# A two-layer graph network on one core: offsets loaded whole, waits carried by the operations or dropped, and one transfer each for types, steps and masks

### What is the reference?

```
h = relu(layernorm(x))                                  # layer 0: relational attention, 8 relations, 4 heads of 64
feat_all = einsum('ni,rhid->rnhd', h, conv_weights)
el = sum(feat_all[type, src] * attn_l[type]);  er = sum(feat_all[type, dst] * attn_r[type])
e = leaky_relu(el + er, 0.2)
ex = exp(e - segment_max(e, dst)[dst]);  alpha = ex / segment_sum(ex, dst)[dst]
x = x + segment_sum(alpha * feat_all[type, src], dst) + bias0
h = relu(layernorm(x))                                  # layer 1: relational convolution
W = einsum('rb,bio->rio', comp, basis)
agg = segment_sum(einsum('ni,rio->nro', h, W)[src, type], dst)
x = x + layernorm(gelu(agg + h @ loop_w + bias1 + h)) * gamma + beta
```

### What was edited?

The two shifted reads of the masks' chain are computed on PE, as a product with a shifted identity plus a product that brings the word from the neighbouring column (two new 128x128 matrices with one entry each, kept in `MX` and `ZR` until those are needed) and a product with a row that holds the border value. The six masks are turned by one transpose on PE, copied by DVE four times over into `MR`, and written to `maskd` by one transfer of 48 rows. For a full group one transfer reads all masks (before: six), one the types (before: four), one the steps (before: four). On SP the loads of group 1's targets and types come behind the masks and steps of group 0. The offsets of the blocks are kept one to a word. In `add` the wait for the addition before stands on the operation itself. Waits that other waits imply are left out on DVE, ACT and PE, and layer 0's fetches count on one semaphore for each slot. `ident` is the middle of a matrix of 130 columns, so that its rows start 4 bytes in.

```diff
-        ident = sb("ident", [128, 128])
+        IDX = sb("IDX", [128, 130])
+        before, ident, after = IDX[:, 0:128], IDX[:, 1:129], IDX[:, 2:130]
...
+            if layer == 0:
+                return d_fe[g % 2][0], sum(16 * GROUPS[i][1] for i in range(g % 2, g + 1, 2))
...
-                sp.wait_ge(s_minus, 1)
-                sp.dma_start(lastd[0:1].rearrange("(a b) -> a b", a=1), MK[0:1, 0, 0:1]).then_inc(d_last, 16)
-                sp.wait_ge(s_m, 1)
-                sp.dma_start(by_chunk(lastd[1:1 + KT * 128]), MB[:, 1, :]).then_inc(d_last, 16)
                 sp.wait_ge(s_m, 2)
                 sp.dma_start(qd.rearrange("(t p) e -> p t e", p=128), TK[:, :, 0:127]).then_inc(d_qd, 16)
-                sp.wait_ge(d_last, 32)
-                sp.dma_start(MB[:, 2, :], by_chunk(lastd[0:KT * 128])).then_inc(d_prev, 16)
...
-                sp.dma_start(by_chunk(contd[0:KT * 128]), MA[:, 4, :]).then_inc(d_cont, 16)
...
-                sp.dma_start(MB[:, 3, :], by_chunk(contd[1:1 + KT * 128])).then_inc(d_next, 16)
-                sp.wait_ge(s_m, 4)
-                for i in range(6):
-                    sp.dma_start(by_chunk(maskd[i]), MA[:, i, :]).then_inc(d_mk, 16)
+                sp.wait_ge(s_mr, 1)
+                sp.dma_start(maskd.rearrange("i t g h k -> (i t) (g h k)"), OHZ[0:48, 7360:7872]).then_inc(d_mk, 16)
...
-                    for a in range(-(-n // 8)):
-                        w = min(8, n - 8 * a)
-                        sp.dma_start(TY[32 * a:32 * a + 32, g % 2, 0:128 * w],
...
+                    a = -(-n // 8)
+                    sp.dma_start(TY[0:32 * a, g % 2, 0:128 * n // a],
+                                 typ[k0:k0 + n, :].rearrange("(a k) e -> a (k e)", a=a).unsqueeze(1).to_broadcast([a, 32, 128 * n // a])
+                                 ).then_inc(d_ty[g % 2], 16)
...
+                    w = 4 if n == G else 1
+                    for h in range(0, 4, w):
+                        sp.dma_start(MK[:, :, n * h:n * h + n * w],
+                                     maskd[:, g // 4, g % 4, h:h + w, 0:n].rearrange("(o i) h k -> o i (h k)", o=1)).then_inc(d_gm, 16)
...
-                    for h in range(4):
-                        sp.dma_start(QQ[n * h:n * h + n, 1:128], qd[k0:k0 + n, :]).then_inc(d_gq, 16)
+                    sp.dma_start(QQ[0:4 * n, 1:128],
+                                 qd[k0:k0 + n, :].unsqueeze(0).to_broadcast([4, n, 127])).then_inc(d_gq, 16)
...
                 load_types(0)
-                load_targets(1)
-                load_types(1)
-                sp.wait_ge(d_mk, 96)
+                sp.wait_ge(d_mk, 16)
                 load_masks(0)
                 sp.wait_ge(d_qd, 16)
                 load_steps(0)
+                load_targets(1)
+                load_types(1)
...
-            pool.memset(ident[:, :], 0.0).then_inc(*o.of())
+            pool.memset(IDX[:, :], 0.0).then_inc(*o.of())
+            pool.memset(MX[:, :], 0.0).then_inc(*o.of())
+            pool.memset(ZR[:, :], 0.0).then_inc(*o.of())
...
+            pool.affine_select(out=MX[:, :], in_=MX[:, :], compare_op=ALU.not_equal, fill=1.0,
+                               base=-127, pattern=[[-1, 128]], channel_multiplier=1).then_inc(*o.of())
...
-                dv.tensor_scalar(b260[:, :], b32[:, 1:64:2], 16, None, ALU.logical_shift_left).then_inc(*o.of())
-                dv.wait_ge(*o.last())
-                dv.tensor_tensor(b260[:, :], b260[:, :], b32[:, 0:64:2], ALU.bitwise_or).then_inc(*o.of())
+                dv.tensor_scalar(b260[:, :], bkt[:, 0:128:2], float(ROW0), None, ALU.mult).then_inc(*o.of())
...
-                dv.wait_ge(d_prev, 16)
+                dv.wait_ge(s_dp, 1)
...
-                dv.wait_ge(d_next, 16)
+                dv.wait_ge(s_nx, 1)
...
+                dv.wait_ge(s_mt, 1)
+                dv.tensor_copy(MR, PB[5][0:48, 384:512].rearrange("p (g k) -> p g k", g=4).unsqueeze(2)
+                               .to_broadcast([48, 4, 4, G])).then_inc(*o.of(s_mr))
...
-                for i, v in enumerate(h for t in two for h in (t & 65535, t >> 16)):
-                    places[k0 // 2 + i] = nc.s_assert_within(dv.snap(v), 0, top, skip_runtime_bounds_check_because=
...
+                for i, v in enumerate(at):
+                    places[k0 // 2 + i] = v
...
                 a = ACC[:, bass.ds(places[i], width)]
+                previous = o.last()
                 dv.wait_ge(s_pair, done + i + 1)
-                dv.wait_ge(*o.last())
-                dv.tensor_tensor(a, a, PB[banks[(done + i) % 3]][:, 0:width], ALU.add).then_inc(*o.of(s_add))
+                dv.tensor_tensor(a, a, PB[banks[(done + i) % 3]][:, 0:width], ALU.add).wait_op(*previous, "sem-ge").then_inc(*o.of(s_add))
...
-                if g:
-                    dv.wait_ge(s_et, g)
                 dv.wait_ge(*o.last())
...
+            pe.wait_ge(s_m, 1)
+            dl, co, no, none = MB[:, 1, :], MA[:, 4, :], MK[0:1, 0, 0:KT], MK[0:1, 1, 0:KT]
+            pe.matmul(PB[5][:, 256:256 + KT], before, dl, start=True, stop=False)
+            pe.matmul(PB[5][:, 257:256 + KT], MX[:, :], dl[:, 0:KT - 1], start=False, stop=False)
+            pe.matmul(PB[5][:, 256:256 + KT], ident[0:1, :], no, start=False, stop=True).then_inc(s_dp, 1)
+            pe.wait_ge(s_m, 3)
+            pe.matmul(PB[5][:, 264:264 + KT], after, co, start=True, stop=False)
...
+            pe.wait_ge(s_m, 4)
+            pe.transpose(PB[5][0:48, 384:512], MA[:, :, :].rearrange("p i t -> p (i t)"), ident[:, :]).then_inc(s_mt, 1)
             scores(0, 0)
```

More of the change, by code:

```diff
@@ L303, in program @@
         d_off = sem("d_off")
-        d_dlt, d_qd, d_last, d_prev, d_cont, d_next, d_mk = (
-            sem(f"d_{n}") for n in ("dlt", "qd", "last", "prev", "cont", "next", "mk"))
+        d_dlt, d_qd, d_mk = (sem(f"d_{n}") for n in ("dlt", "qd", "mk"))
         d_tab = [sem(f"d_tab{i}") for i in range(2)]
@@ L346, in landed @@
         def landed(layer, g, k):
-            sums = [sum(16 * max(0, min(8, GROUPS[i][1] - 8 * k)) for i in range(g % 2, stop, 2)) for stop in (NG + g % 2, g + 1)]
-            return d_fe[g % 2][k], (sums[0] if layer else 0) + sums[1]
+            if layer == 0:
+                return d_fe[g % 2][0], sum(16 * GROUPS[i][1] for i in range(g % 2, g + 1, 2))
+            before = sum(16 * GROUPS[i][1] for i in range(g % 2, NG, 2)) if k == 0 else 0
+            return d_fe[g % 2][k], before + sum(16 * max(0, min(8, GROUPS[i][1] - 8 * k)) for i in range(g % 2, g + 1, 2))
         class Order:
@@ L582, in _, with fetch @@
                 pool.indirect_dma_start(TK[:, t, :], None, skey, at).then_inc(d_off, 16)
-            def fetch(g, tab, width, done):
+            def fetch(layer, g, tab, width):
                 k0, n = GROUPS[g]
@@ L600, in _ @@
             for g in range(NG):
-                fetch(g, tab0, ROW0, 0)
+                fetch(0, g, tab0, ROW0)
             pool.wait_ge(s_mm, 10 * NB)
@@ L607, in _ @@
             for g in range(NG):
-                fetch(g, tab1, D, NPAIR)
+                fetch(1, g, tab1, D)
             for b in range(1, NB, 2):
@@ L710, in edge_counts @@
                 dv.wait_ge(*o.last(2))
+                dv.memset(MK[0:1, 0:2, 0:KT], 0.0).then_inc(*o.of())
+                dv.wait_ge(*o.last())
                 dv.memset(MK[0:1, 0, 0:1], -1.0).then_inc(*o.of(s_minus))
@@ L827, in masks @@
             def masks():
-                df, dl, dp, cn = (MB[:, i, :] for i in range(4))
+                df, dl = MB[:, 0, :], MB[:, 1, :]
+                dp, cn = PB[5][:, 256:256 + KT], PB[5][:, 264:264 + KT]
                 ga, gb, mf, mb, co, gr = (MA[:, i, :] for i in range(6))
@@ L923, in load_places @@
                 k0, n = GROUPS[g]
[L924 to L931 removed]
+                at = nc.values_load_multi_w_load_instructions(
+                    b260[k0 // 128:k0 // 128 + 1, k0 % 128 // 2:(k0 % 128 + n) // 2], engines=[VE],
+                    min_val=0, max_val=(NB - 1) * ROW0, skip_runtime_bounds_check_because=
+                    "the number of the block is clamped to NB - 1 on the chip")[1]
+                for i, v in enumerate(at):
+                    places[k0 // 2 + i] = v
             def add(i, width, done):
                 a = ACC[:, bass.ds(places[i], width)]
+                previous = o.last()
                 dv.wait_ge(s_pair, done + i + 1)
[L938 to L939 removed]
+                dv.tensor_tensor(a, a, PB[banks[(done + i) % 3]][:, 0:width], ALU.add).wait_op(*previous, "sem-ge").then_inc(*o.of(s_add))
             def types(g):
@@ L944, in types @@
                 rows_, w = 32 * -(-n // 8), 64 * min(n, 8)
-                dv.wait_ge(d_ty[g % 2], sum(16 * -(-GROUPS[i][1] // 8) for i in range(g % 2, g + 1, 2)))
-                if g:
-                    dv.wait_ge(s_es, g)
+                dv.wait_ge(d_ty[g % 2], 16 * (g // 2 + 1))
                 for i in range(0, 128 * min(n, 8), 512):
                     dv.wait_ge(s_sc, scored(g, i // 512))
```

(5 more changed lines are left out.)

87 lines of the change are left out of this document (21 added, 66 removed).

### Where does the old version spend its time?

How to read it: one execution, slowest core, us unless ns; L and a number is a source line. 1 busy time by engine, 2 the same in 40 slices (tenths; PEclk the granted TensorE clock), 3 DMA queues, 4 the chain that set the end, 5 groups by cost and what they waited for, 6 DMA issues and landing times.

```text
span 3178.5 us, 28797 instructions
## 1 busy us (share of the span) xinstructions
PE 1891.4 (60%) x8239; PEld 1481.9 (47%) x8239; DVE 1604.1 (50%) x3312; ACT 531.8 (17%) x1039; POOL 2041.8 (64%) x2173
## 2 busy tenths in 40 slices
PE   2985065656555666565459965656565555656551
PEld 1774054444444444444348854444444444444441
DVE  4652277677777777777677742222222222222225
ACT  1332222222222222222114410000000000000002
POOL 3662557777777777777600047777777777777773
PEclk8998577777777777777789977676777777686865
DMA  5446745444455445444714443333333333333354
GB/s 156 180 165 146 114 134 142 142 140 142 139 139 143 137 141 139 142 140 142 111 37 159 162 133 106 105 106 105 106 105 105 105 105 106 105 106 105 106 96 72
DMA packets 178100, 394.66 MB, mean 124 GB/s; under 512 B 57400, under 2 KB 99878, under 8 KB 169620
## 3 DMA queue, kind: packets, MB, share of 16 engines
q0 software_dynamic: 96128, 264.31, 32.5%
q1 hardware_dynamic: 78724, 123.76, 12.1%
q10 hardware_dynamic: 3088, 4.74, 0.6%
HBM read 320.79 MB, written 72.12 MB: 124 GB/s over the span
## 4 chain that ended last, share of the span: by engine, by line
POOL 30%; issue 10%; PE 7%; DVE 2%; DMA 1%; ACT 0%; DVEq 0%; POOLq 0%; SPq 0%
POOL Z L592 29%; PE PB L1370 6%; DMA Z<-tab,KI 0%; PE PB L1407 0%; PE PB L1408 0%; DVE ACC L1218 0%; ACT ACC L1343 0%; DVE st L1206 0%; DVE X L1220 0%; DVE wx L659 0%; DMA tab<-Z 0%; POOL ACC L613 0%; DVE OHZ L657 0%; PE PB L1359 0%; DVE ACC L939 0%
## 5 line engine op out<-in xcount | busy, mean ns | idle before, releaser
L592 POOL DMA_INDIRECT Z<-tab,KI x1992 | 1885.5, 947 | 997.3 <-issue 599.6
L1407 PE MATMUL PB<-Z,OHZ 128*128 128x260 f32 (+1 forms) x1992 | 820.3, 503 | 595.5 <-DMA Z<-tab,KI 394.2
L939 DVE TENSOR_TENSOR ACC<-ACC,PB 128x260 f32 (+1 forms) x996 | 421.2, 423 | 1057.4 <-PE PB L1408 949.6
L1407 PEld LDWEIGHTS PB<-Z,OHZ 128*128 128x128 f32 x1992 | 467.2, 251 | 750.7 <-DMA Z<-tab,KI 431.5
L1408 PE MATMUL PB<-Z,OHZ 128*128 128x260 f32 (+1 forms) x1992 | 756.6, 469 | 0.0
L1408 PEld LDWEIGHTS PB<-Z,OHZ 128*128 128x128 f32 x1992 | 492.0, 247 | 106.8
L1370 PE MATMUL PB<-wh,hx 128*128 128x512 f32 (+1 forms) x1080 | 352.9, 398 | 21.4 <-DVE wx L659 11.9
L971 DVE TENSOR_TENSOR Z<-Z,PB 128x2048 f32<-128x2048 f32 (+1 forms) x125 | 283.9, 2272 | 0.0
L1370 PEld LDWEIGHTS PB<-wh,hx 128*128 128x128 f32 x1080 | 206.0, 195 | 64.4 <-ACT wh L1279 15.2
L1475 PE MATMUL PB<-pick,ERM 128*128 128x16 f32 (+1 forms) x504 | 111.7, 371 | 201.6 <-DVE ERM L951 201.6
L1343 ACT ACTIVATE ACC<-ACC 128x256 f32<-128x256 f32 x30 | 9.3, 400 | 1267.8 <-DVE ACC L939 1267.8
(11 more groups left out here) (212 smaller groups left out, 1326.5 us busy)
## 6 DMA issues: line engine op xcount, KB each, us to landing
Z<-tab,KI POOLq DMA_INDIRECT x1992, 2.8
OHZ<-dlt SPq DMA_DIRECT2D x31, 1024.0 KB
tab<-Z SPq DMA_DIRECT2D x30, 1040.0 KB, 4.0
tab<-Z SPq DMA_DIRECT2D x30, 1024.0 KB, 4.7
TD<-typ SPq DMA_DIRECT2D x124, 64.0 KB
out<-X SPq DMA_DIRECT2D x5, 640.0 KB
MK<-maskd SPq DMA_DIRECT2D x186, 0.5 KB
w1d<-Z SPq DMA_DIRECT2D x2, 1024.0 KB, 6.8
```

Source lines behind the costliest of these rows:

```text
L592: pool.indirect_dma_start(FE[:, g % 2, k, 0:width], None, tab, at).then_inc(d_fe[g % 2][k // 8], 16)
L939: dv.tensor_tensor(a, a, PB[banks[(done + i) % 3]][:, 0:width], ALU.add).then_inc(*o.of(s_add))
L1407: pe.matmul(p, OH[:, slot, 2 * q, :], FE[:, g % 2, 2 * q, 0:width], start=True, stop=False)
```

### How fast was the old version?

| | |
|---|---|
| three runs | 3177.47, 3182.35, 3186.82 us (median 3182.35) |
| the profiled execution | 3180.19 us, of which the span from first to last instruction is 3178.5 us |
| granted TensorE clock, mean over the span | 0.769 of full speed |
| busy: PE, PEld, DVE | 1891.4 us (60%), 1481.9 us (47%), 1604.1 us (50%) |
| busy: ACT, POOL | 531.8 us (17%), 2041.8 us (64%) |
| instructions in the profile | 28797 |

### Faster or slower?

Faster: a run takes 1.8% less time than it did.

Eight executions of each kernel, and one profiled execution of each besides:

| | before | changed |
|---|---|---|
| median of 8 runs | 3182.43 us (3177.23 to 3187.40) | 3126.41 us (3124.24 to 3129.64) |
| ratio, 95% interval | | 0.9824 (0.9813 to 0.9835) |
| profiled execution, its span | 3180.19, 3178.5 us | 3127.56, 3125.8 us |
| granted TensorE clock | 0.769 | 0.771 |
| instructions in the profile | 28797 | 26143 |

What follows compares the result with a forecast made beforehand. POOL, with one indirect transfer per chunk at 1.25 us a fetch, was taken to bound both layers. Gains of 44.25 + 4.5 + 0.2 = 48.95 us from 3180.19 gave 3131.2, plus 2.16 for the median, 3133; range 3122 to 3152.

Steps and rivals of the forecast that it cites:

- The start: Start of layer 0's groups: the shorter masks' chain removes POOL's first two long waits for PE, 44.25 us together.
- the targets' landing: Start of layer 0: time from issue to landing of the targets' transfer, taken as 10 us between 5.4 and 34.4.
- the second wait: POOL's wait for PE eight fetches after the first one in group 2: 6.82 us, of which 6.52 was to go.
- the bounds 319 to 348: Start of layer 0: range in us for when the attention side is ready, forecast at 323.5.
- The additions: Layer tails: ready offsets and the wait on the operation save 4.5 us in layer 0's, bounds 0 and 6.
- the rival of the tail that keeps its gaps: Layer 0's tail: PE's banks are the limit, so the gaps stay; 3138 us, chance 0.10.
- Where it runs beside the fetches: Inside the groups: additions are hidden where POOL runs, by DVE's 5.7 us of spare time a group.
- The sum: Whole kernel: 44.25 + 4.5 + 0.2 = 48.95 us off 3180.19, giving 3131.2; with 2.16 for the median, 3133.
- layer 1's end: Layer 1's tail: 14 additions mostly behind PE, gain 0 to 0.5 us, taken as 0.2.
- A start that goes only in part: Start of layer 0: masks' write and read-back each take 34.4 us, total gain 33.9; 3148 us, chance 0.08.
- Late gathers through merged transfers: Groups' fetches: merged transfers delay the gather, slower by 99 us at 5 us late; 3232 us, chance 0.05.
- a slower PE by the shifted `ident`: Table builds: turns against rows starting 4 bytes in cost up to 32 us for both; 3165 us, chance 0.03.

Runs made afterwards that it cites:

- the first profile: Profiled execution of the changed kernel from its first measurement: 3127.56 us, span 3125.8 us.
- both old parts: Changed kernel with block offsets packed two to a word and the wait ahead of the addition, as before: 3137.88 us, ratio 0.9817.
- second profile: Profile of the unedited changed kernel from when it was timed again: median 3127.71 us, ratio 0.9814.
- the second measurement: The changed kernel timed again without edits, beside the kernel before on one chip: 3127.71 us against 3185.43, ratio 0.9814.
- both halves put back: Changed kernel with shifts through device memory and six word-by-word mask writes again, all else new: 3176.15 us, ratio 0.9968.
- the two kernels with half of the old chain: Changed kernel with only the shifts through memory again, 3135.40 us (0.9863), or only the word-by-word mask writes again, 3137.41 us (0.9870).

### Why was the prediction right, and where it missed?

**The start.** Right in place, mechanism and size: 43.4 of 44.25. The mask copy was forecast to end at 292.9 and ended at 292.10, the targets' issue for 297.5 and came at 296.64, EV(0) for 331.4 and 332.23, EV(1) for 372.1 and 372.31. One price was off: the targets' landing was put at 10 us, since the steps' write would be under way; it took 6.4 (296.64 to 303.03), and the 3.6 us were under the fetches anyway. What decided was the comparison with the gather, and that the second wait was followed too. Two readings were loose, and nothing hung on them. In the kernel before the targets' issue at 339.81 came when SP had done with the six writes (326.79 + 12.92 = 339.71), not when ER3 ended at 331.35; only in the changed kernel does ER3 set it. And the bounds 319 to 348 take the issue at 297.5 alone: with its own 291 to 300 they are 312 to 350, and the release would still come at 368, before the 370.55 at which it is needed.

**The additions.** 4.5 forecast for layer 0's tail, 4.96 measured by the first profile, 2.9 by the second. With PE's busy time taken off it is 4.0 to 4.1 by both (13.9 to 9.9 and 9.8): the size nearly holds, and some 0.9 of the first profile's 4.96 was luck, PE being faster in that execution (36.78 against 37.70 before). The way was only half right. The mean gap before an addition, forecast at 0.16 us, is 0.20 in the first profile and 0.27 in the second (6.0 and 8.0 over 30). Of the 9.2 us of idle time 3.2 went in the first, and 5.3 of what is left are now waits for PE, which were 3.5; PE is next in line, as the rival of the tail that keeps its gaps said. Waits left out elsewhere in the tail give 0.8 to 0.9 us by the same estimate: that much less is left, PE's time taken off, with both old parts than before (13.1 to 13.9), and in the changed kernel than in the kernel that has its chain and additions alone (9.8 to 10.7). That PE sets the rest shows in the tail of the changed kernel in its first and in its second profile (columns as above), which took 46.67 us at a mean granted clock of 0.85 and 48.68 at 0.79, with PE busy 36.78 and 38.87 us and DVE the same:

```profile
1546.63:1593.30 46.67, 36.78 (x154) 28.29 (x154) 38.78 (x101) 2.31 (x5) 0.00 (x0) 0.85 0.09 9
```

```profile
1546.26:1594.94 48.68, 38.87 (x154) 29.72 (x154) 38.85 (x101) 2.31 (x5) 0.00 (x0) 0.79 0.08 9
```

**Where it runs beside the fetches.** Right: 83 us of DVE's time gave none.

**The sum.** It missed by 7 of 56 us. The failing step is that every stretch but three was written down with a difference of nothing, or 0.2 for layer 1's end, and that its terms were read from one execution. Measured against forecast, the profiles show 2.5 us more at the two layers' ends, where landings differ from execution to execution (with key 0 in the padding 9.24 to 11.14 in layer 0, 16.41 to 19.07 in layer 1), 0.9 more at the end of the program, 0.5 more in layer 0's tail, 0.7 more in three other rows and 0.9 less at the start: 3.7. The other 3.4 come from the place of the two executions among their runs. The 0.9 at the end recurs: the stretch behind layer 1 is 52.6 to 53.0 us in the three kernels that keep all waits, and 51.4 to 51.8 in the nine that leave them out. Why is open; the arithmetic of that stretch is the same. Since the second measurement gives 59 (55 to 63), a few us stay without a place in any trace here. The old chain is a candidate, not shown: the six writes held SP for 12.92, 17.61 and 24.58 us in the three profiled kernels that have them, and the two waits behind the chain cost POOL 44.25 us before and 50.0 with both halves put back, but the kernel before was profiled once.

**The range.** That the time lies in it is in part luck. The lower end, 3122, stood 5 us below the forecast's own 3127 for a start in which dropped waits give more. The start gave 43.4, less than forecast; the time fell below 3127 for the reasons under the sum.

**The rivals.** A start that goes only in part, priced 15 us above the forecast, did not come; the two kernels with half of the old chain show such a case, at 9 us of waits. Late gathers through merged transfers did not come, nor did a slower PE by the shifted `ident`: layer 1's table took 219.54 us and 219.65 before. That the tail stays limited by PE came in part, as said.

### What carries over to other kernels?

A wait at the start of a pipeline is worth what it sticks out from under the work beside it. Here two delays that each cost 9 us alone cost 50 together, so taking out either one gives 41 of the 50. Before counting instructions that go, ask which engine's time they are: 83 us came off DVE and none off the kernel, and the only visible ones were in the stretches where the fetches had ended. There a wait on the operation rather than ahead of it was worth up to 0.20 us for each addition of 0.42, and only as long as PE did not set the pace.

### What did the runs show of the hardware?

- Gathers of 128 copies of one row landed after 12.8 to 15.9 us, and with the DMA engines 90% busy at 82 GB/s; gathers of 128 different rows took 2.8 us. Padding indices that are all zero cost 23.5 us here, 0.8% of the kernel.
- A wait ahead of an addition on VectorE left a gap of 0.20 us, with the register instruction for the address behind it, and unpacking the offset 0.05 to 0.08 more; with the wait on the addition three of them ran in 1.34 us, each of 0.42.
- Six transfers of single words held SP for 12.9 to 24.6 us and the next transfer's issue for up to 17.2 more; one transfer of 48 rows with four times the words was issued in 0.32.
